# Four layers on one core: attention in steps of two heads, expert regions in DRAM, the recurrence in gate halves, and the last norm from the expert tiles

**Profile.** The page is one execution under the profiler, slowest core; times in us unless marked ns, Lnnn a source line. Parts: engine busy times, 40 slices in busy tenths (PEclk is TensorE's granted clock), DMA queues, the critical chain, the costliest instruction groups (busy, mean ns, idle before and its releaser), DMA issues. The chain is left out here.

```text
span 887.0 us, 11568 instructions
## 1 busy us (share of the span) xinstructions
PE 620.2 (70%) x3496; PEld 453.2 (51%) x3496; DVE 485.5 (55%) x1242; ACT 278.6 (31%) x659; POOL 150.0 (17%) x165
## 2 busy tenths in 40 slices
PE   3779989897999789898799514990378666307720
PEld 1356667565677556676678414880134344206620
DVE  4476665765656765657545432553856563505534
ACT  0153444433434333444434201550232222003310
POOL 3010000100000100000000143006533454060044
PEclk9998999988999899999999855996588778558975
DMA  9800000000000000000000051211000000012212
GB/s 377 293 1 1 1 1 1 1 1 1 1 1 1 1 1 1 1 1 1 1 1 1 1 232 51 60 50 42 12 0 0 1 1 1 0 50 75 80 45 71
DMA packets 29760, 32.39 MB, mean 37 GB/s; under 512 B 3216, under 2 KB 28048, under 8 KB 29072
## 3 DMA queue, kind: packets, MB, share of 16 engines
q1 hardware_dynamic: 27664, 27.60, 9.0%
q0 software_dynamic: 2048, 4.20, 1.6%
HBM read 21.56 MB, written 10.22 MB: 36 GB/s over the span
## 5 line engine op out<-in xcount | busy, mean ns | idle before, releaser
L556 ACT ACTIVATE work<-bank,nmax 128x512 f32<-128x512 f32 x128 | 87.9, 687 | 224.5 <-DVE nmax L921 224.5
L685 PE MATMUL bank<-work,arena 128*32 128x128 f32 x1024 | 142.4, 285 | 0.0
L685 PEld LDWEIGHTS bank<-work,arena 128*32 128x32 f32 x1024 | 104.7, 113 | 32.9 <-ACT work L563 12.1
L909 DVE COPY_PREDICATED bank<-ca,bank 128x128 f32<-128x128 uint32 x128 | 37.8, 295 | 140.3 <-PE bank L668 140.2
L666 PE MATMUL bank<-arena 128*128 128x512 f32 (+3 forms) x256 | 96.1, 458 | 1.0 <-DVE bank L909 0.8
L921 DVE TENSOR_REDUCE nmax<-bank 128x1 f32<-128x512 f32 x128 | 88.5, 691 | 4.5
L676 PE MATMUL bank<-ca,work 128*128 128x128 f32 x512 | 88.4, 298 | 1.1 <-ACT work L563 1.1
L563 ACT ACTIVATE work<-bank 128x512 f32<-128x512 f32 x128 | 75.6, 591 | 38.0 <-PE bank L676 37.4
L594 ACT ACTIVATE work<-bank,arena 128x128 f32<-128x128 f32 x156 | 46.1, 366 | 120.1 <-PE bank L771 120.1
L471 POOL TENSOR_SCALAR rstd<-mv 128x4 f32<-128x4 f32 x8 | 1.5, 193 | 416.3 <-DVE mv L882 416.3
L676 PEld LDWEIGHTS bank<-ca,work 128*128 128x128 f32 x512 | 56.6, 146 | 28.1 <-issue 24.9
(11 more groups left out here) (144 smaller groups left out, 895.3 us busy)
## 6 DMA issues: line engine op xcount, KB each, us to landing
arena<-wp_in SPq DMA_DIRECT2D x1, 4624.0 KB, 21.5
arena<-wp_in SPq DMA_DIRECT2D x1, 4494.0 KB
slots_in<-zeros SPq DMA_DIRECT2D x18, 192.0 KB, 4.0
xt<-slots_in SPq DMA_DIRECT2D x54, 64.0 KB, 1.8
slots_out<-work SPq DMA_DIRECT2D x54, 64.0 KB, 1.5
cb<-cb_in SPq DMA_DIRECT2D x1, 2263.0 KB, 16.8
arena<-ct_in SPq DMA_DIRECT2D x1, 2048.0 KB, 9.7
ca<-ca_in SPq DMA_DIRECT2D x1, 1098.0 KB, 5.1
```

The lines of the kernel that those rows point to most:

```text
L556: eng.activation(prob[:, u % AHEAD, :], SCORE[u % AHEAD][:, :], ACT.Exp, bias=nmax[:, u % AHEAD, :], accum_out=rsum[:, m % 3, j:j + 1]).th ...
L685: mm = eng.matmul(CTX[m % 2][HP * j:HP * (j + 1), 0:P], vv[:, b % 2, t, h * HP:(h + 1) * HP], probT[:, u % 2, t * P:(t + 1) * P], start=(t ...
```

**Starting point.**

- timed runs, median (range): 888.68 us (886.69 to 891.02)
- profiled execution, its span: 887.0 us
- PE busy: 620.2 us, 70%
- weight loads busy: 453.2 us, 51%
- DVE busy: 485.5 us, 55%
- ACT busy: 278.6 us, 31%
- POOL busy: 150.0 us, 17%
- mean granted TensorE clock: 0.858 of full speed
- moved by DMA: 32.39 MB

**Computes.**

```
xn = layernorm(x) * gamma + beta;  8 heads of 16
q, k, v = xn @ Wq + bq, xn @ Wk + bk, xn @ Wv + bv;  p = pos_encoding @ Wp
score = ((q + u) k^T + rel_shift((q + v_bias) p^T)) / sqrt(128)
x = layernorm(x + softmax(score) v @ Wo + bo)
xn = x * rsqrt(mean(x*x)) * rms_w;  e = argmax(xn @ gate)       # 8 experts, F = 512
x = layernorm(x + topscore * (silu(xn @ W1[e] + b1[e]) @ W2[e] + b2[e]))
proj, gate = split(layernorm(x) * gamma1 + beta1) @ W_in + b_in
u = silu(conv3(proj) + conv_b) * sigmoid(gate)
a, b, c = sigmoid(u Wa + ba), sigmoid(u Wb + bb), tanh(u Wc + bc)
state = a * state + b * u;  y = c * state + u                   # along 512 tokens
x = layernorm(x + (x + y @ Wo1 + bo1))
e = argmax(x @ router)                                          # 14 experts, F = 256
out = layernorm(x + prob[e] * (gelu(x @ w1[e] + b1[e]) @ w2[e] + b2[e]))
```

**Modification.** All four layers keep their arithmetic up to the order of operations. The diff has 2172 lines; here is its core.

**Attention.** 64 steps, each of two heads of one query tile. Queries are kept once for a group of four heads, and a product contracts over the 32 rows of its head. Diagonal tiles of both heads lie side by side in bank 4, and VectorE's three operations take both heads at once; the shifted diagonal is made by POOL beforehand (`delta`).

```diff
+    diagonal(0).then_inc(s_d0, 1)      # qa[32 rows of head 0] x ka[32 rows of head 0]
+    before(1)
+    before(0)
+    behind(1)
+    behind(0)
+    eng.wait_ge(s_d0, s + 1)
+    diagonal(1).then_inc(s_score, 1)
```

```diff
+                    for j in range(HG):
+                        h = g * HG + j
+                        mm = eng.matmul(CTX[HP * j:HP * (j + 1), 2 * P * hh:2 * P * (hh + 1)],
+                        vv[:, b % 2, t, h * HP:(h + 1) * HP], probT[:, v % 2, j, t, :],
+                        start=(t == 0), stop=(t == TB - 1))
```

```diff
+    at(base + 31, ("job", "logits", b))
+    at(base + 32, ("job", "rank", b))
+    at(base + 33, ("scatter", b))
```

**Recurrence.** One norm less: the two inverse roots of `sum` are made together (`both_deviations`), `cv`'s first term is ScalarE's, `c * state + u` is left as two products on TensorE (eight instead of four of 128 columns for each tile beside the bias), and the plan names halves of gates:

```diff
+        ("conv", 0), ("sc", 0), ("in", 1), ("u", 0), ("sg", 1), ("z", 2), ("conv", 1), ("gate", 0, 0), ("turn", 2),
+        ("sc", 1), ("u", 1), ("sum", 3), ("scan", 0, 0), ("gate", 0, 1), ("z", 3), ("scan", 0, 1), ("gate", 1, 0),
```

```diff
+    for k, g in enumerate(groups):          # 10 groups of up to three, then two of one
+        rsqrt(mv1[:, at, 1], scale1[:, at], n, 1.0, 1e-5, (s_var1, g[-1] + 1))
+        eng.tensor_scalar(shift1[:, at], mv1[:, at, 0], -1.0, None, ALU.mult)
+        eng.tensor_tensor(shift1[:, at], shift1[:, at], scale1[:, at], ALU.mult)
+        if k >= 2:
+            for m in groups[k - 2]:
+                send(m)                     # indirect DMA of 128 rows to out
```

More of the change, by code:

```diff
@@ L106, in plan_attention @@
[L106 to L110, removed]
-            put(e)
[L112 to L131, removed]
@@ new lines, in plan_attention, with at @@
+    later = {}
+    def at(step, *events):
+        later.setdefault(step, []).extend(events)
+    for e in (("stats", 0), ("normz", 0), ("ids", 0), ("kd", 0), ("job", "pem", 0), ("job", "wqT", 0), ("job", "fold", 0),
+              ("job", "bias", 0), ("job", "zT", 0), ("job", "t1", 0, 0), ("job", "t2", 0, 0), ("job", "k", 0, 0),
+              ("kb", 0, 0), ("q", 0, 0), ("job", "corr", 0)):
+        put(e)
+    for i in range(TB):
+        put(("delta", 0, i))
+    at(0, ("job", "v", 0))
+    at(1, ("job", "k", 0, 1), ("kb", 0, 1))
@@ new lines, in plan_attention @@
+    for m in range(1, B * NG):
+        for i in range(TB):
+            at(8 * m + 2 * i - 6, ("delta", m, i))
+    for b in range(B):
+        base = per * b
+        at(base + 12, ("job", "ctxT", 2 * b))
+        at(base + 20, ("job", "ctxT", 2 * b + 1))
+        at(base + 21, ("job", "cxT", b))
+        at(base + 22, ("job", "out", b), ("post", b))
+        at(base + 23, ("post2", b))
+        at(base + 24, ("rms", b))
+        at(base + 28, ("xn2", b))
+        at(base + 30, ("job", "xT", b))
+        at(base + 31, ("job", "logits", b))
+        at(base + 32, ("job", "rank", b))
+        at(base + 33, ("scatter", b))
@@ new lines, in plan_attention @@
+    plan += [("score", 0), ("exp", 0, 0), ("exp", 0, 1), ("score", 1)]
+    for s in range(STEPS + 2 * per + 2):
+        if s < STEPS:
+            plan.append(("turn", s, 0))
+        if TB <= s < STEPS + TB:
+            plan.append(("values", s // TB - 1, s % TB))
+            if (s // TB - 1) % 2 == 1 and s % TB == TB - 1:
+                plan.append(("ctx", (s // TB - 1) // 2))
+        if s < STEPS:
+            plan.append(("turn", s, 1))
+        if s + 1 < STEPS:
+            plan += [("exp", s + 1, 0), ("exp", s + 1, 1)]
+        for e in later.pop(s, []):
+            put(e)
+        if s + 2 < STEPS:
+            plan.append(("score", s + 2))
@@ L214, in sem @@
             return ctx.enter_context(nc.semaphore(name))
-        bank = [ctx.enter_context(nc.psum_tensor(f"bank{i}", [P, 512], F32)) for i in range(8)]
+        banks = ctx.enter_context(nc.psum_tensor("banks", [P, 8, 512], F32))
+        bank = [banks[:, i, :] for i in range(8)]
         ca = sb("ca", [P, WIDE_A])
@@ L782, in result @@
                     mm.then_inc(s_y[l], 1)
-                for m in range(2 * RING):
-                    transpose(m, m % RING, m // RING)
+                for m in range(nt):
+                    transpose(m)
                     if m >= 1:
```

1536 lines of the change are left out of this document (897 added, 639 removed).

**After the run.** The edit saved 33.6% of the run time.

The changed kernel takes 595.52 us (median of four runs, 586.93 to 597.35), the kernel before took 889.52 in the same runs. The ratio is 0.6641, 95% interval 0.6591 to 0.6691; it leaves out executions over 1.5% above their kernel's fastest (here 597.33 and 597.35), so it is a little under the quotient of the two medians, 0.6695. The prediction was 593, range 545 to 655.

The account below looks back on a forecast made before the run. TensorE bounds attention; POOL's indirect DMAs set three stretches outside it; the recurrence waits from engine to engine. Stages 25 + 275 + 31 + 52 + 10.5 + 128 + 70 = 591.5, plus 1.7: 593 us, range 545 to 655.

Parts of the forecast that it names:

- The loop through PT: Attention step: turn, copy, turn, copy, next exponential through one bank; 3.4 us, taken as the floor over TensorE's 3.16.
- the 0.37 for waits on the job bank: Attention: 0.37 us a step for job-bank waits and late evacuations, from a third of the old waits.
- 0.53: Attention: projection and output jobs of three batches inside the steps, 34 us over 64 steps, 0.53 us a step.
- The one assumption without a row of its own: Attention scores: two heads in different array rows overlap, 1.35 us a step instead of 2.18 serially.
- row groups don't run together: Rival, 20%: attention scores of two heads run serially, step 5.1 us, kernel 644 us.
- half clock in attention: Rival, 3%: PT-loop waits keep TensorE at 1.2 GHz with serial scores, step 9.0 us, kernel 894 us.
- POOL beside VectorE: Attention: about 90 us of POOL work over 275 us slows VectorE's three operations by 0.
- The zero fill: 25.5 MB of zero regions written by DMA, landed by 280 us even at a quarter of the old rate; cost 0.
- The ends of attention: First scores at 25 us; from the last transposes to the first expert tile 31 us, before 47.9.
- way to z: From the first experts' last result to z: scatter, landing, read, sum, moments, roots and hops; 10.5 us, before 23.3.
- starting some 6 late: Second experts and end: POOL's 61 us of work starts some 6 us late, giving 67 before landing.
- POOL's queue as the bound: Second experts and end: POOL's 30 scatters (38 us) and 12 root groups (23), together 61 us, set the time.

Follow-up runs that it names:

- heads-serial run: Against the changed kernel, a semaphore holds the second head's score products until the first head's are done; 796.82 us, ratio 0.8935 to the kernel before.
- one order: Against the changed kernel, TensorE does the scores of the step after next between the two turns; 594.84 us, ratio 0.668 to the kernel before.
- heads in blocks: Against the changed kernel, all first-head score products precede the second head's instead of alternating; 609.88 us, ratio 0.6853 to the kernel before.

**Why the prediction came out.**

**Attention, 275 forecast, 262.1 measured.** The sum of TensorE's own time for a step was 3.16, measured 3.28 to 3.30: scores 1.28 (forecast 1.35), values 0.64 (0.65), transposes 2 x 0.42 (2 x 0.38), 0.17 at two changes of shape (four at 0.1), and 0.21 between the values and the second turn, which the forecast did not have. The step's row maxima at 1.22 and merges at 0.43 are as worked out from the earlier trace rows. Wrong was what I put on top. The loop through PT exists and is 3.32 us long in the record (first turns at 272.92 and 276.24, the weight loads of both released by an exponential); that is 0.04 above TensorE's own 3.28, not 0.24, so it costs next to nothing, and in steps with a job it is covered. And the 0.37 for waits on the job bank do not exist. Jobs lie fully bare, 0.86 for a product of 512 columns and 0.43 for four transposes (4.14 and 3.71 against 3.28), and 3.28 + 0.53 is 3.81, where the steps from the 13th on take 3.82 on the mean. At 3.82 each 64 steps would be 244. Of the other 18 us in 262.1 some 11 are half clock at the start, of which the forecast knew nothing (the first eight steps took 44.2 us, at 4.14 each they would be 33); the rest I did not assign. In the two kernels with the same attention whose start was short it took 252.5 and 252.8, so against those the forecast is 22 us too long and not 13.

**Row groups.** The one assumption without a row of its own, taken over from the earlier trace rows with 20% against it, held, and carries more than its price there (51 us): with the heads forced apart the kernel is 200 us longer, about 58 of it for the overlap, 32 for the semaphore's hop, the rest with the lower clock. The rival "row groups don't run together" is refuted by the heads-serial run, not only by starts in a trace. The rival "half clock in attention" (3%) was one edit away. It had asked for serial scores and for waits of the PT loop as the cause; in that run TensorE was recorded busy for 99% and was granted 0.65 to 0.67 all the same.
The Trainium skill, "TensorE: Matmul & The Clock Gate" (Part 3: Packing small matmuls), says that products in different row groups run concurrently; the runs agree, 1.28 us with the heads alternating where one behind the other took 2.69 with a hop of about 0.5. The Trainium skill, "TensorEngine Tiling (Array Packing)" (Key Properties), has a drain at a change of tiling mode; the 0.17 idle in front of the first value load agrees.

**POOL beside VectorE.** 32 `delta` (1.04 us each) and the rest, 118 us where the forecast had about 90, cost VectorE nothing: 1224 ns for the maximum over 1024, where 691 + 4 x 132 = 1219 follows from the earlier trace rows.

**The zero fill.** Forecast at nothing. DMA was busy until about 180 us; steps of one kind are alike on both sides of it, 4.14 and 3.71 us before and after, so it did not slow them. That it cost nothing anywhere else was not tried.

**The ends of attention, first experts, way to z.** 34.8 for 31, 51.1 for 52, 11.0 for 10.5. In the first the granted clock was 0.75; of TensorE's 22.0 us there 11.6 are the eight products without use, which the forecast had no term for. What they cost or save was not tried.

**Recurrence.** 123.1 for 128. The reason given, that a scan can start with half the gates and the next batch's input is not held, is worth 16.9 us by experiment, both parts together.

**Second experts and end, 70 forecast, 87.1 measured: the term that was mis-sized.** The step that failed is "starting some 6 late". POOL's queue as the bound was right (shorter roots on POOL shortened the stage by 4.3), and its length nearly: first to last send 57.2 us, forecast 61 with the last one. But the first send stands 21.7 us behind the first tile's transpose, since sends are two groups behind their roots and roots wait for three tiles; tile 0 had been normalised 8.4 us before it was sent. That is +15.7. And 8.3 us lie between the last send's start and the end of the kernel, where I had 3.8 for the send and its landing: +4.5; the record shows 0.97 of issue and a landing of some 2.2, and not what the rest is. Three groups' roots were done before the first send, 5.7 by my price, and the nine in the stretch cost about 2.2 for 1.91: together with the sends' 1.28 that takes off 2.5. That makes +17.7, and 69.5 of my sum had been rounded to 70. The chain's own rows, at the end of the changed kernel:

```profile
582.90 0.58 POOL L510 TENSOR_TENSOR scale<-scale,half 128x1 f32<-128x1 f32 x1
583.47 0.22 POOL L623 TENSOR_SCALAR shift<-mv 128x1 f32<-128x1 f32 x1
583.77 0.19 POOL L627 TENSOR_TENSOR shift<-shift,scale 128x1 f32<-128x1 f32 x1
584.00 0.49 ACT L817 ACTIVATE arena<-arena,shift,scale 128x128 f32<-128x128 f32 x1 [5.16 <-POOL shift L627]
584.56 1.08 POOL L616 DMA_INDIRECT out<-arena  x1 [0.60 <-ACT arena L817]
585.95 0.98 POOL L616 DMA_INDIRECT out<-arena  x1 [0.30 <-issue]
587.23 0.97 POOL L616 DMA_INDIRECT out<-arena  x1 [0.30 <-issue]
```

The last tile's transpose was at 557.77; 30 us later POOL is still sending.

**What to carry to other kernels.**

Where a queue is the bound, write down when its first piece can start, for its length was easy and its start was 16 us off. Work done ahead of that start is off the queue; a start made earlier by leaving such work for later gains little (4.1 us sooner, 0.9 at the end). Read idle time of the weight loads only beside the matmul row of the same microseconds, since a product that streams many columns leaves the loader idle. Check a releaser that a record names by counting: if the piece it stands for had been ready long before, the idle time is something else. Compare single stages, and steps far from the start, before you believe a whole time: one order looked equal only by its start. An order of products is worth a test for its clock too: with one head behind the other, more went with the lower granted clock (about 120 us) than with their own time and hop (90).

**What the runs showed of the hardware.**

- Two products of 32 rows each in different rows of the array start 0.01 us apart and pass together, in fp32. Alternating heads in the queue takes 1.28 us for the scores of a step, heads in blocks 1.61, forced apart 2.69 with a hop of about 0.5, and 4.98 at the low clock.
- The granted clock does not follow from TensorE being recorded busy: 0.67 at 99% busy with the heads forced apart, 1.00 at 95% in the changed kernel, as this row shows.

```profile
62.00:190.00 128.00, 121.10 (x993) 79.62 (x992) 90.53 (x174) 81.65 (x139) 68.29 (x66) 1.00 1.00 175
```

  What differs is how many products share the array. I did not separate that from the gaps that the semaphore leaves, so the cause of the low level stays open. With the heads in blocks, overlapping in part and without such gaps, it was 0.99 to 1.00.
- At the start of attention the clock fell to its lower level (0.50, 1.2 GHz), in the changed kernel's profiled execution at 31.3 us, after waits of 0.88, 0.61 and 1.01 us. It stayed there for 31 us, in the other kernels' executions for 7 to 41, with steps of 7.05 us for 4.14. With those waits filled it stayed at 1.00 in the one profiled execution. For the four executions of the changed kernel only the mean clocks are on record, 0.906 for the shortest and 0.891, 0.887 and 0.884 for the others; that this start is what differs between them agrees with that, but is not shown.
- An inverse root by power on POOL took 0.58 us for one column, 0.88 to 1.25 for three, 1.04 for four and 1.64 to 1.67 for eight. These are the ranges of three, nine, eight and eight calls; for four columns 1.01 to 1.05 but for one of 1.40, 1.04 is the median.
